# The second half's expert sums are fetched, joined and normed in the heads' stage, chunk by chunk

## The diff under test

The experts' stage fetches only the first half's sums; its statistics, one norm of 16 tiles and the rounding of the last stage's weights move in between the second half's pairs on VectorE (the norm is applied after the loop, by VectorE alone). Slots and gates of the second half go through DRAM to the heads' stage. There GpSimd fetches the second half's 32 sums in order of chunks, VectorE joins and norms each chunk between its splits of earlier chunks, and TensorE turns a late chunk when it is normed. The first of the three bf16 terms moves from VectorE to ScalarE, the third from GpSimd to VectorE for the first four chunks, and the filling of `keys` from VectorE to GpSimd, behind the fetches. On the issuing queue the loads of the first pair of heads stand, as before, behind the stores of the first four chunks and ahead of the others.

```diff
@@ -977,6 +987,14 @@
                 if load_of(n)[1] == 0 and m < GROUPS * LOADS_IN:
                     load_rows(m)
                 store_sums(n)
+                if n == HAND_AT:
+                    sp.wait_ge(slot_ready, GROUPS)
+                    sp.dma_start(a["late_slots"], d.slot_row[:, GROUPS - 1, :]).then_inc(handed, 16)
+                    sp.wait_ge(gates_set, 1)
+                    sp.dma_start(a["late_gates"], d.gate[:, GROUPS - 1, :, :].rearrange("p k t -> p (k t)")).then_inc(handed, 16)
+            sp.wait_ge(handed, 32)
+            for i in range(2):
+                sp.wait_ge(sums_out[i], 16 * PAIRS_IN)
 
         @block.gpsimd
         def _(pool):
@@ -1027,8 +1045,7 @@
                 keep_low(c)
             for g in range(GROUPS):
                 send_rows(g)
-            for g in range(GROUPS):
-                fetch_sums(g)
+            fetch_sums(0)
 
...
                 if u >= 2 and is_pair(u - 2):
                     keep_sums(u - 2)
+            sc.wait_ge(var_ready, 1)
+            sc.activation(rstd[:, :], rstd[:, :], ACT.Sqrt).then_inc(std_ready, 1)
             for u in range(UNITS_ALL - 2, UNITS_ALL):
                 keep_sums(u)
-            scalar_norm(sc, act, rstd, shift, norm)
 
...
@@ -1487,21 +1505,27 @@
                     set_gates(dve, chain, d, choice, moe.down_inverse, 0, exp_ready)
                 if u == EXPONENTS_AT + 5:
                     set_gates(dve, chain, d, choice, moe.down_inverse, 1, exp_ready)
+                    dve.engine_nop().then_inc(gates_set, 1)
+                if u >= ROUND_FROM and (u - ROUND_FROM) % 2 == 0 and (u - ROUND_FROM) // 2 < PIECES:
+                    if u == ROUND_FROM:
+                        dve.wait_ge(ffn_in, 16 * (2 * IT + 1))
+                    round_ffn_weights(dve, chain, w_all, w_power, w_scale, w_inverse, (u - ROUND_FROM) // 2)
                 i = plan[u][1] - PAIRS_IN - JOIN_FROM if is_pair(u) else -1
                 if 0 <= i < FETCHES // 2:
                     join(2 * i)
                     join(2 * i + 1)
-            dve.wait_ge(ffn_in, 16 * (2 * IT + 1))
-            for piece in range(PIECES):
-                round_ffn_weights(dve, chain, w_all, w_power, w_scale, w_inverse, piece)
-            for tile in range(GROUP):
-                statistics(tile)
-            for n in range(FETCHES, 2 * FETCHES):
-                join(n)
-                if n >= FETCHES + GROUP + 1:
-                    statistics(n - FETCHES - 1)
-            statistics(TILES - 1)
-            vector_norm(dve, chain, act, stats, mean, rstd, shift, tmp, norm)
+                if GROUP // 2 < i <= FETCHES // 2:
+                    statistics(2 * i - GROUP - 2)
+                    statistics(2 * i - GROUP - 1)
+                if i == FETCHES // 2:
+                    dve.wait_ge(chain.sem, chain.base + chain.k)
+                    layer_norm_scale(dve, chain, stats, mean[:, :], rstd[:, :], tmp[:, :])
+                    dve.engine_nop().then_inc(var_ready, 1)
+            dve.wait_ge(std_ready, 1)
+            chain(dve.reciprocal(rstd[:, :], rstd[:, :]))
+            for t in range(GROUP):
+                dve.tensor_scalar(act[:, t, :], act[:, t, :], mean[:, t:t + 1], rstd[:, t:t + 1],
+                                  ALU.subtract, ALU.mult)
 
 
...
         block = s.block()
 
-        LOADS = 8
+        LOADS = 7
+        OFF_VECTOR = 2
+        PER_CHUNK = PICKS * TPC
+
+        NORM_BEHIND = (0, 2, 4, 5)
+
+        def late_tile(n):
+
+            c, rest = divmod(n, PER_CHUNK)
+            k, t = divmod(rest, TPC)
+            return k, TPC * c + t
+
...
         @block.sync
         def _(sp):
+            sp.dma_start(slot_row[:, :], a["late_slots"]).then_inc(slots_in, 16)
+            sp.dma_start(ident[:, :], a["ident"]).then_inc(ident_in, 16)
             sp.dma_start(lora_a[:, :, :], a["lora_a"]).then_inc(loaded, 16)
             sp.dma_start(lora_b[:, :, :], a["lora_b"]).then_inc(loaded, 16)
-            sp.dma_start(ident[:, :], a["ident"]).then_inc(loaded, 16)
             sp.dma_start(mask[:, :], a["head_mask"]).then_inc(loaded, 16)
-            sp.dma_start(w_t[:, :, :], a["l1_w_qv_t"]).then_inc(loaded, 16)
-            sp.dma_start(bias_qk[:, :], a["l1_b_qk"]).then_inc(loaded, 16)
-            sp.dma_start(bias_v[:, :], a["l1_b_v"]).then_inc(loaded, 16)
-            sp.dma_start(w_k[:, :], a["l1_w_k"]).then_inc(loaded, 16)
-
...
+            def store(c):
+                row, slot = divmod(c, 2)
...
             load_pair(sp, queries, keys, q_dram, k_dram, 0, 0, pair_in[0])
-            with sp.Fori(2, ROWS) as row:
-                for slot in range(2):
-                    store(row, slot)
+            for c in range(LATE, CHUNKS):
+                store(c)
 
...
         @block.tensor
         def _(pe):
-            pe.wait_ge(loaded, 16 * LOADS)
...
-            def turn(c, slot):
+            def turn(c):
+                if c >= LATE:
+                    pe.wait_ge(vector_normed, c - LATE + 1)
+                    pe.wait_ge(scalar_normed, c - LATE + 1)
                 wait_count(pe, x_kept, c - 1)
                 for t in range(TPC):
-                    mm = pe.transpose(turn_ps[slot][:, t * P:(t + 1) * P], act[:, TPC * c + t, :], ident[:, :])
+                    mm = pe.transpose(turn_ps[c % 2][:, t * P:(t + 1) * P], act[:, TPC * c + t, :], ident[:, :])
                 mm.then_inc(turned, 1)
 
...
+            pe.matmul(v_ps[1][0:1, 0, :], bias_v[:, :], mix[:, 1, :], start=True, stop=True).then_inc(folded, 1)
             pe.wait_ge(cleared, 1)
-            turn(0, 0)
-            turn(1, 1)
             pe.wait_ge(w_ready, 1)
-            project(0, 0)
-
-            for c in range(1, CHUNKS):
-                if c + 1 < CHUNKS:
-                    turn(c + 1, (c + 1) % 2)
-                project(c, c % 2)
+            for c in range(CHUNKS):
+                if 2 <= c + 1 < CHUNKS - 1:
+                    turn(c + 1)
+                project(c)
+                if c + 1 == CHUNKS - 1:
+                    turn(c + 1)
 
...
-            keep_x(1, 1)
+            def keep_high(c):
+                sc.wait_ge(full_ready, 2 * c + 2)
+                wait_count(sc, terms_out[c % 2], ROW_STORES * (c // 2))
+                sc.activation(terms[:, c % 2, 1:5:3, :], full[:, c % 2, :, :], ACT.Copy).then_inc(top_ready, 1)
+
+            def norm_chunk(c):
+                sc.wait_ge(var_ready, c + 1)
+                at = slice(TPC * c, TPC * (c + 1))
+                sc.activation(rstd[:, at], rstd[:, at], ACT.Sqrt).then_inc(std_ready, 1)
+                sc.wait_ge(shift_ready, c + 1)
+                for t in range(TPC * c + OFF_VECTOR, TPC * (c + 1)):
+                    last = sc.activation(act[:, GROUP + t, :], act[:, GROUP + t, :], ACT.Identity,
+                                         bias=shift[:, t:t + 1], scale=rstd[:, t:t + 1])
+                last.then_inc(scalar_normed, 1)
+
+            keep_x(0)
+            keep_x(1)
...
-                keep_x(2 * row + 1, 1)
-                keep_projected(row, 0)
-                keep_x(2 * row + 2, 0)
-                keep_projected(row, 1)
-            keep_x(CHUNKS - 1, 1)
-            keep_projected(ROWS - 1, 0)
-            keep_projected(ROWS - 1, 1)
+            for c in range(CHUNKS):
+                keep_projected(c)
+                keep_high(c)
+                if c in NORM_BEHIND:
+                    norm_chunk(NORM_BEHIND.index(c))
+                if 2 <= c + 2 < CHUNKS:
+                    keep_x(c + 2)
 
...
         @block.gpsimd
         def _(pool):
-            def last_term(c, slot):
+            def fetch(n):
+                wait_count(pool, joined, n - FETCH_RING + 1)
+                k, t = late_tile(n)
+                at = k * GROUP + t
+                pool.indirect_dma_start(fetched[:, n % FETCH_RING, :], None, a["late_sums"],
+                                        bass.IndirectOffsetOnAxis(slot_row[:, at:at + 1], 0)
+                                        ).then_inc(fetch_in[n % FETCH_RING // 2], 16)
+
+            def last_term(c):
                 pool.wait_ge(high_ready, c + 1)
-                pool.tensor_tensor(terms[:, slot, 2:4, :], rest[:, slot, :, :], terms[:, slot, 0:6:5, :],
-                                   ALU.subtract).then_inc(terms_ready, 1)
+                pool.tensor_tensor(terms[:, c % 2, 2:4, :], rest[:, c % 2, :, :], terms[:, c % 2, 0:6:5, :],
+                                   ALU.subtract).then_inc(late_terms, 1)
 
             pool.memset(ones[:, :], 1.0).then_inc(cleared, 1)
-            with pool.Fori(0, ROWS) as row:
-                for slot in range(2):
-                    last_term(2 * row + slot, slot)
+            pool.wait_ge(slots_in, 16)
+            for n in range(FETCHES):
+                fetch(n)
+            pool.memset(keys[:, :, :], -1.0).then_inc(keys_set, 1)
+            for c in range(LATE, CHUNKS):
+                last_term(c)
+
```

(124 more changed lines are left out.)

67 lines of the change are left out of this document (40 added, 27 removed).

## What the kernel has to compute

```python
x = _layernorm(x + _L0_attn_ref(x, ...))   # attention along the axis of length 4
x = _layernorm(x + _L0_ffn_ref(x, ...))    # 14 routed experts (top 2) + 2 shared
x = _layernorm(x + _L1_attn_ref(x, ...))   # 16 heads of 8 over 1024 tokens, LoRA on q and v
x = _layernorm(x + _L1_ffn_ref(x, ...))    # fp4-rounded gated feed-forward

# L0_ffn, after the router:
masked = masked / (masked.sum(axis=-1, keepdims=True) + EPS)
routed_out = jnp.einsum('end,ne->nd', routed, masked)
return (routed_out + shared).reshape(B, T, D)

# L1_attn, head of it (q and v with their LoRA terms folded into the weights by the kernel):
qkv = (x @ w_qkv + b_qkv).reshape(Bb, Nn, 3, H, HD).transpose(2, 0, 3, 1, 4)
```

## Where the time went without the edit

| | before |
|---|---|
| median of 3 runs | 1343.59 us |
| profiled execution, its own time | 1338.95 us |
| its span | 1336.8 us |
| PE busy | 1071.5 us (80%) |
| DVE busy | 1065.9 us (80%) |
| ACT busy | 835.8 us (63%) |
| POOL busy | 319.3 us (24%) |
| granted TensorE clock, mean | 0.89 |
| indirect fetches of sums, POOL | 64 x 964 ns |
| same, from issue to landing | 2.4 / 2.6 / 3.8 us (min, median, max) |
| q and k term stores in the heads' stage | 16 x 384 KB, 2.9 and 3.4 us to land |
| PE busy from 360 to 400 us | 0 us |
| DVE busy from 360 to 400 us | 18.2 of 40 us |

### One profiled run, no edit

The page is one execution under the profiler, slowest core; times in us unless marked ns, Lnnn a source line. Parts: engine busy times, 40 slices in busy tenths (PEclk is TensorE's granted clock), DMA queues, the critical chain, the costliest instruction groups (busy, mean ns, idle before and its releaser), DMA issues. The chain is left out here.

```text
span 1336.8 us, 23904 instructions
## 1 busy us (share of the span) xinstructions
PE 1071.5 (80%) x7186; PEld 454.2 (34%) x7186; DVE 1065.9 (80%) x1469; ACT 835.8 (63%) x1645; POOL 319.3 (24%) x330
## 2 busy tenths in 40 slices
PE   6865678988208759999999999999999989746884
PEld 1345446767205412222222222222222222334664
DVE  3798798646654389999899898998999989576987
ACT  2315757767212218888788787888888878542543
POOL 3865576335441320000000000000000000013430
PEclk9885789988657759999899998999999989967997
DMA  9400013444111410101001010010101140100002
GB/s 298 149 1 17 24 40 97 127 119 128 52 36 65 152 36 17 28 24 31 25 25 30 22 29 25 24 30 23 28 27 26 28 115 6 40 2 0 1 1 63
DMA packets 79405, 67.31 MB, mean 50 GB/s; under 512 B 11696, under 2 KB 66000, under 8 KB 79312
## 3 DMA queue, kind: packets, MB, share of 16 engines
q1 hardware_dynamic: 75216, 57.81, 15.1%
q0 software_dynamic: 4096, 8.40, 2.2%
HBM read 37.07 MB, written 28.84 MB: 49 GB/s over the span
## 5 line engine op out<-in xcount | busy, mean ns | idle before, releaser
L2068 DVE TENSOR_REDUCE at_peak<-at_score_ps 128x2 f32<-128x1024 f32 x512 | 603.7, 1221 | 54.8 <-PE at_score_ps L1918 50.2
L2009 ACT ACTIVATE at_weights<-at_key_ps 128x512 f32<-128x512 f32 x1024 | 533.1, 604 | 112.7 <-PE at_key_ps L1941 102.0
L1941 PE MATMUL at_key_ps<-queries,keys 50*128 50x512 bf16 x1024 | 314.7, 390 | 35.5 <-ACT at_weights L2009 27.7
L1918 PE MATMUL at_score_ps<-keys,queries 48*128 48x512 bf16 x1024 | 264.5, 401 | 20.3 <-DVE at_peak L2068 14.4
L1954 PE MATMUL at_out_ps<-at_weights,at_values 128*32 128x512 f32 x2048 | 278.9, 617 | 0.7 <-ACT at_weights L2009 0.7
L1941 PEld LDWEIGHTS at_key_ps<-queries,keys 50*128 50x128 bf16 x1024 | 78.1, 95 | 374.2 <-ACT at_weights L2009 339.6
L1884 POOL TENSOR_TENSOR at_level<-at_top,at_unit 128x16 bf16<-128x16 f32 x32 | 7.1, 222 | 389.9 <-DVE at_top L2059 389.9
L1918 PEld LDWEIGHTS at_score_ps<-keys,queries 48*128 48x128 bf16 x1024 | 57.4, 95 | 101.2 <-DVE at_peak L2068 85.9
L1004 POOL DMA_INDIRECT expert_rows<-ex_h_pack,ex_slot_row x64 | 74.7, 1167 | 32.1 <-issue 18.9
L1015 POOL DMA_INDIRECT ex_fetched<-expert_sums,ex_slot_row x64 | 61.7, 964 | 78.4 <-DMA expert_sums<-ex_sums 53.9
L1875 POOL COPY at_values<-vals 128x128 f32 (+1 forms) x32 | 9.2, 289 | 235.0 <-PE at_out_ps L1954 235.0
(11 more groups left out here) (326 smaller groups left out, 1718.3 us busy)
## 6 DMA issues: line engine op xcount, KB each, us to landing
keys<-k_terms SPq DMA_DIRECT2D x192, 32.0 KB
queries<-q_terms SPq DMA_DIRECT2D x192, 32.0 KB
expert_rows<-moe_blank SPq DMA_DIRECT2D x2, 2944.0 KB, 16.3
expert_sums<-ex_sums SPq DMA_DIRECT2D x46, 128.0 KB
ex_rows<-expert_rows SPq DMA_DIRECT2D x22, 256.0 KB, 3.3
heads_out<-at_out_sb SPq DMA_DIRECT2D x128, 32.0 KB, 1.6
q_terms<-hd_terms SPq DMA_DIRECT2D x8, 384.0 KB, 2.9
k_terms<-hd_terms SPq DMA_DIRECT2D x8, 384.0 KB, 3.4
```

Of the source, the lines that this page charges most:

```text
L1918: mm = pe.matmul(score_ps[half][:, hh, :], queries[at:at + STACK, slot, qt * P:(qt + 1) * P], keys[at:at + STACK, slot, half * CHUNK:(half ...
L1941: pe.matmul(key_ps[at % BANKS][:, :], keys[lines, slot, kt * P:(kt + 1) * P], queries[lines, slot, half * CHUNK:(half + 1) * CHUNK], start ...
L2009: sc.activation(weights[:, kt % 2, hh, half * CHUNK:(half + 1) * CHUNK], key_ps[at % BANKS][:, :], ACT.Exp).then_inc(tile_used, 1)
L2068: dve.tensor_reduce(peak[:, slot, half, :, qt:qt + 1], score_ps[half][:, :, :], AX.X, ALU.max).then_inc(peak_done, 1)
```

## Expected

The bound was a serial chain: fetches paced by GpSimd's issue, then the heads' stage. 1343.6 us less 34 for the overlap plus 2 for rounding gave 1311, predicted as 1310 us, range 1300 to 1322.

## On the chip

Faster: a run takes 1.4% less time than it did.

The changed kernel took 1324.45 us (median of 4 runs, 1321.55 to 1328.14) against 1343.95 us for the kernel before (median of 4, 1340.1 to 1345.31). The ratio is 0.9861, with a 95% interval of 0.9828 to 0.9894: faster by 19.5 us, clear of the scatter of the runs. That is the forecast direction, but 2.5 us above the top of the forecast range.

The account below looks back on a forecast made before the run.

Parts of the forecast that it names:

- Where the stage begins: The heads' stage still waits for the experts' last stores, starts at about 350 us, first fetch near 352.5.
- The 2 us charged for rounding the weights: Experts' stage: rounding of 9.4 us, now between pairs, falls partly into VectorE's idle time and costs 2 us.
- How long the fetches take: Heads' stage: fetches keep the pace of one per 1.26 us, the last issued no earlier than 392 us.
- a full ring of eight buffers: Heads' stage: held-up joins also hold up fetches through their eight buffers, part of perhaps 8 us in all.
- What held the end of the stage: VectorE's fixed order in the heads' stage: a split waiting for its projection holds up joins, perhaps 8 us in all.
- What came behind the last joins: Heads' stage: last chunk normed by 399 us, then projection, split and store, roughly 15.2 us plus 4.
- the floor of 415: Earliest end of the heads' stage, near 415 us; the forecast expected it later, near 430.
- The issuing queue: Heads' stage: first pair's twelve loads wait for the key fill, late chunks' stores behind them; an earlier hold was 5.89 us.
- The stages behind: The stages after the heads' stage were taken as unchanged, with no term in the sum.
- the forecast 34 us: Saving from overlapping fetches and heads' stage: its end moves from 464.4 to 430 us.

Follow-up runs that it names:

- the three edits together: Changed kernel with last joins ahead of chunk 5's split, first cast ahead of the values' copy, and useless transposes in two TensorE waits: 1307.53 us, ratio 0.9696.

## Afterwards

### Why the kernel became faster, and why the forecast was too low

**The main cause of the gain.** The heads' stage now starts 49.5 us earlier, under the fetches of the second half's expert sums instead of behind them. (The second half's chunks, 4 to 7, are the late ones.) Of the 19.5 us gained, 12.4 remain when the interleaving is taken out: with all late chunks joined and normed before the first split, the kernel took 1331.97 us, against 1344.36 for the kernel before on the same chip. Two things are then off the way from the last join to the first split, which shrank from 23.6 to 6.6 us, while the last join itself came 4.0 us later. One is the stage's fixed front, its loads and the folding of the weights: 15.2 us from the stage's start to the first split in the kernel before. The other is most of the norm, since one chunk is left to norm and not 32 tiles: the norm and the change of stage took 8.3 us before. No run parts the two. The interleaving of joins, norms and splits, the most elaborate part of the change, adds the rest: the stage is 9.8 us shorter with it and the median 7.5 us lower (1331.97 to 1324.45), though the intervals of the two ratios overlap (0.9863 to 0.9943 and 0.9828 to 0.9894).

**Where the stage begins: right.** The forecast had the heads' stage at about 350 us and the first fetch near 352.5. They came at 350.27 and 352.43. The experts' stage ends when its last stores have landed, and nothing that was added delayed them by more than 0.85 us. The 2 us charged for rounding the weights between pairs was too much.

**How long the fetches take: right.** The forecast had the last fetch at 392 us and up to 8 us of hold-ups behind a full ring of eight buffers. It was issued at 398.33. VectorE waited for a fetched sum only once in the stage, 2.3 us.

**What held the end of the stage: the step that failed.** The forecast named the right mechanism, a split that waits for its projection and holds up the joins behind it, and sized it wrong: "perhaps 8 us in all", so the last joins at about 403 us. They ended at 417.7, after 22.7 us of hold-ups and not 8. It was no wait for data. The last four joins stood in VectorE's queue behind the split of chunk 5. That split waited 6.85 us for ScalarE's cast, the cast stood behind the copy of the values, and that copy waited for TensorE's value matmuls. TensorE in turn had waited 8.2 us for the norm of chunk 6 before it could turn that chunk and then project chunk 5. With the last joins moved ahead of that split they ended at 405.1 us, and the kernel took 1314.09 us. With only the cast moved ahead of the values' copy the stage shrank by 12.5 us and the kernel took 1307.84 us, below the forecast of 1310. About 3 of the 12.5 us came in another way: the norm of chunk 6 no longer ran beside GpSimd's filling of the keys (0.60 us instead of 3.60).

One more order on this path was not tried. In TensorE's queue the projection of chunk 5 stands behind the turn of chunk 6. Its input was copied by 391.2 us and the matmuls ahead of it ended at 394.9, so it could have run in the 8.2 us in which TensorE waited for that norm.

**What came behind the last joins: right in the sum, by luck in part.** The forecast put 4 us for the norm, 15.2 for one chunk's way and 4 for the rest there, 23.2 us; it took 23.6 (417.7 to 441.33). But the 15.2 us were read from the start of the stage in the kernel before, with its loads of weights, and the last chunk has none of these. In their place it had a cast that began 4.7 us behind the projected copy and matmuls at 0.50 of the clock. With the cast moved ahead, the same stretch took 19.0 us (410.25 to 429.23). The forecast's own terms also don't add up to what it wrote: 399, 15.2 and 4 give 418 and not the floor of 415, and with 8 us more 426, so 4 us of its 430 have no term.

**The issuing queue: wrong.** The forecast counted on the first pair's twelve loads to hold back the stores of the late chunks. They did stand ahead of the first of these stores, but no cast in the stage waited for a store, so it cost nothing. With the keys filled early by VectorE the loads began 5.3 us sooner, the stage was 1.7 us longer and the time was 1324.3 us, the same.

**TensorE's clock: not in the forecast.** In the kernel before, the granted clock over the heads' stage was 0.79, after the change 0.65. After the wait of 8.2 us it stood at 0.50, the level of 1.2 GHz, and a query projection took 1.91 us instead of 1.02 at 2.4 GHz. That was not the only place: six of the eight chunks began with a query projection of 1.91 to 2.07 us, three of eight with one of 1.85 to 1.91 in the kernel before. From 420 us on the clock was 0.50 to the end of the stage. With transposes without use in the two waits for the last norms it was 0.77, the stage 7.5 us shorter and the time 1315.24 us. The turn of chunk 6 came no earlier in that run, so the clock made this gain. The Trainium skill, "TensorE: Matmul & The Clock Gate", section "What's actually happening", says that the default state is throttled and that activity releases the throttle. By that rule, the trace agrees: added activity raised the clock at unchanged useful work. Queue order and clock are not two sums to add: with both mended and the last joins moved as well, the stage was 76.5 us, 2 us below the cast's order alone, and the median (1307.53 us) the same.

**The stages behind: taken as unchanged, and this is open.** In the profiled executions the part behind the heads' stage took 872.4 us before and 878.5 after, and 875.3 to 885.4 in the six other kernels. All eight run the same number of instructions on each engine there (4777 matmuls each). The one profile of the kernel before is the lowest of the eight, so a small loss there is not ruled out, and no run tests it. The clock there differs between profiles: from 1130 to 1145 us, where the attention's last matmuls ran, it was 0.50 after the change, and 0.89 at the same place before (1153.1 to 1168.1). Scatter is the likelier reading, since the seven profiles with the change differ among themselves by 10 us. The total depends on it: the attention starts 23.1 us earlier, which alone would give 1320.9 us, inside the forecast range. That the time lies 2.5 us above the range is thus due in part to this stretch; that the gain is far from the forecast 34 us is due in the main to the late joins.

**The range.** It ended at 1322 and the time was 1324.45. Its upper part allowed for 12 us of trouble beyond the sum in a stage in which several engines take turns; the hold-up of the joins alone was 14.7 us larger than its term. The mistake was in sizing each engine's queue by its own work, without following one chunk through all of them in program order.

### What to carry to other kernels

When two stages are overlapped by hand, most of the gain can lie in the plain part: here starting the second stage's loads and constants, and most of the norm, under the first's last transfers gave 12.4 of 19.5 us. Before interleaving further, write down each engine's queue and look at every instruction for what stands ahead of it and waits for another engine: with a cast moved ahead of a copy that it did not need, the stage was 12.5 us shorter. If such waits empty TensorE, its matmuls behind them can take nearly twice as long (1.91 us against 1.02 here), so look at the granted clock of the stretch, not only at its busy share.

### What the runs showed of the hardware that was not expected

**GpSimd holds VectorE up, and the kind of instruction matters.** A norm instruction (one tensor and two scalars per row) that started beside GpSimd's fill of the keys ended with it: two took 3.60 us, against 0.66 or 0.60 elsewhere. Joins, which read two tensors, were held by GpSimd's subtraction (four took 2.99 or 3.00 us against 1.13), and so was a shift of four columns (2.18 us against 0.16). Beside the fill joins were not held: in the kernel with the three edits together two ran in the middle of it and took 0.61 us as elsewhere (timelines of POOL and DVE).

```profile
397.48 3.54 POOL L1801 MEMSET keys<- 128x4096 bf16 x1
...
399.12 0.61 DVE L1828 SCALAR_TENSOR_TENSOR act<-hd_fetched,hd_gate,act 128x128 f32<-128x128 f32 x2 [0.64 <-DMA hd_fetched<-expert_sums,hd_slot_row]
```

The Trainium skill, "SBUF — State Buffer", section "SBUF: two separate sides", describes a port pair that whoever starts first holds for a whole instruction, and that a VectorE instruction with two inputs in SBUF contends for only against a GpSimd instruction that reads SBUF. These traces agree on which pairs contend: the joins and the shift were held beside the subtraction, which reads, and the joins were not held beside the fill, which only writes. Who started first they do not show: the shift is recorded 0.03 us ahead of the subtraction that held it.

**Indirect fetches slow down beside splits.** GpSimd's fetch took 0.94 us as a rule, but seven of the 32 took 1.41 to 1.93 us, six beside instructions of a split and one beside joins. Three of them ended 0.12 us after the split's bf16 cast did, as this one (timelines of POOL and DVE of the kernel after):

```profile
369.36 1.72 POOL L1779 DMA_INDIRECT hd_fetched<-expert_sums,hd_slot_row  x1 [0.30 <-issue]
370.27 0.69 DVE L1808 CAST hd_terms<-hd_rest 128x1024 bf16<-128x1024 f32 x1
```

Together with the ring's waits 7 us were lost over 32 fetches. It cost next to nothing here, since the joins waited for a fetched sum only once.

**Matmuls without use can pay.** 52 transposes in two waits made this kernel 9.2 us faster at the median (1324.45 to 1315.24); against its own runs of the kernel before each, the ratios are 0.9776 and 0.9861, and their intervals overlap. Together with the two mended orders they brought nothing more that could be measured.
